# A softplus bound on ScalarE, an earlier scan, merged x operations and a reordered head in a scan-and-FFN kernel

## What was changed

The bound on the exponential moves from VectorE to ScalarE: Exp of min(a, 17) is computed as Relu(17 - a), then Exp(17 - that). `cap` goes. The scan of the fourth hidden tile goes ahead of other work in VectorE's step; the split of the normalised x into high and low parts is one operation over both channel halves rather than two; in the head, batch 0 is loaded by one DMA, batch 1 after three more weights, and the transposition of batch 1 and the statistics of batch 2 go behind the convolution of batch 0.

```diff
-            return 64 if isinstance(n, int) and n == 0 else 32 * (n - r) + 64
+            return 32 * (n - r) + (16, 64)[r]
...
-            for g in range(4):
-                sp.dma_start(x_in[32 * g:32 * g + 32, 0, :, :], x_plain[0, 32 * g:32 * g + 32]).then_inc(d_x[0], 16)
+            sp.dma_start(x_in[:, 0, :, :], x_plain[0]).then_inc(d_x[0], 16)
...
                 if name == "w1":
                     sp.dma_start(cols[:, :], columns).then_inc(d_cols, 16)
+                if name == "B":
                     load_x(1, 1)
...
+            def below_bound(n, j):
...
+                act.wait_ge(p_dl, HD * n + j + 1)
+                act.activation(softp[:, j % 2, :], hb[:, 3 * (j % 2), :], ACT.Relu, scale=-1.0,
+                               bias=sp_b[:, j:j + 1]).then_inc(a_relu, 1)
             def exp_u(n, j):
...
-                act.wait_ge(p_dl, HD * n + j + 1)
-                act.activation(softp[:, j % 2, :], hb[:, 3 * (j % 2), :], ACT.Exp, bias=col("dl_b", j)).then_inc(a_exp, 1)
+                act.wait_ge(a_relu, HD * n + j + 1)
+                act.activation(softp[:, j % 2, :], softp[:, j % 2, :], ACT.Exp, scale=-1.0,
+                               bias=sp_b[:, HD:HD + 1]).then_inc(a_exp, 1)
             def ln_1p(n, j):
-                act.wait_ge(v_cap, HD * n + j + 1)
+                act.wait_ge(a_exp, HD * n + j + 1)
...
-            def xn_hi_of(n, r, c):
+            def xn_hi_of(n, r):
-                act.activation(xn_hi[:, c, :], mb[:, c, :] if first(n) else xnT[:, c, :], ACT.Copy).then_inc(a_xnhi, 1)
+                act.activation(xn_hi[:, :, :], mb[:, :, :] if first(n) else xnT, ACT.Copy).then_inc(a_xnhi, 1)
...
             def step(t, u):                                  # ScalarE
+                below_bound(t - 1, 0)
+                hidden_hi(t - 2, u, 3)
                 exp_u(t - 1, 0)
-                xn_hi_of(t, u, 0)
+                xn_hi_of(t, u)
                 ln_1p(t - 1, 0)
-                exp_u(t - 1, 1)
-                hidden_hi(t - 2, u, 3)
-                xn_hi_of(t, u, 1)
+                below_bound(t - 1, 1)
...
+                exp_u(t - 1, 1)
                 ln_1p(t - 1, 1)
...
                 decay(t - 1, 0)
-                exp_u(t - 1, 2)
+                below_bound(t - 1, 2)
                 ssm_out(t - 2, 1, False)
                 ssm_out(t - 2, 1, True)
-                exp_u(t - 1, 3)
+                exp_u(t - 1, 2)
+                below_bound(t - 1, 3)
                 decay(t - 1, 1)
                 ln_1p(t - 1, 2)
+                exp_u(t - 1, 3)
                 ln_1p(t - 1, 3)
...
-            def cap(n, j):
...
             def step(t, u):                                  # VectorE
+                x_aggregate(t + 1)
                 gated_B(t - 2, 3)
-                x_aggregate(t + 1)
-                cap(t - 1, 0)
-                xn_lo_of(t, 0)
                 hidden_state(t - 2, 3)
+                xn_lo_of(t)
                 x1_stats(t - 3, 1 - u)
                 delta_of(t - 1, 0)
-                cap(t - 1, 1)
-                xn_lo_of(t, 1)
...
-                    x_stats(2, 0)
...
-                cap(t - 1, 2)
...
-                cap(t - 1, 3)
...
-                transpose_x(t + 1, 1 - u)
+                if not first(t):
+                    transpose_x(t + 1, 1 - u)
...
                 x_lo_of(t, u, 1)
                 if first(t):
+                    transpose_x(1, 1)
+                    x_stats(2, 0)
                     quantise_ffn()
```

More of the change, by code:

```diff
@@ L36 @@
 ROUND_MAGIC = 1.5 * 2.0**23
-EXP_CAP = 2.0**62
+SP_BOUND = 17.0
 BIG = 3.0e38
@@ L87, in build @@
         cd_b = sb("cd_b", [P, CD])
+        sp_b = sb("sp_b", [P, HD + 1])
         g_row = sb("g_row", [P, D])
@@ L186, in build @@
         a_xn, a_xnhi, a_tap, a_xs, a_xshi = (sem(n) for n in ("a_xn", "a_xnhi", "a_tap", "a_xs", "a_xshi"))
-        a_exp, a_ln, a_decay, a_hhi = (sem(n) for n in ("a_exp", "a_ln", "a_decay", "a_hhi"))
+        a_relu, a_exp, a_ln, a_decay, a_hhi = (sem(n) for n in ("a_relu", "a_exp", "a_ln", "a_decay", "a_hhi"))
         a_s, a_shi, a_gate, a_zhi, a_x1n = (sem(n) for n in ("a_s", "a_shi", "a_gate", "a_zhi", "a_x1n"))
@@ L193, in build @@
             sem(n) for n in ("v_xst", "v_xag", "v_xnlo", "v_tap", "v_conv", "v_xslo"))
-        v_cap, v_delta, v_da, v_cum, v_gated, v_h = (
-            sem(n) for n in ("v_cap", "v_delta", "v_da", "v_cum", "v_gated", "v_h"))
+        v_spb, v_delta, v_da, v_cum, v_gated, v_h = (
+            sem(n) for n in ("v_spb", "v_delta", "v_da", "v_cum", "v_gated", "v_h"))
         v_slo, v_z, v_x1, v_x1st, v_x1ag, v_ext, v_chain = (
@@ L351, in _ @@
                     load_x1(0)
-                    sp.wait_ge(v_xnlo, CD * B)
+                    sp.wait_ge(v_xnlo, B)
                     load_x1(1)
@@ L421, in front_product @@
                 if m == 0:
-                    pe.wait_ge(v_xnlo, CD * n + CD)
+                    pe.wait_ge(v_xnlo, n + 1)
                 if not absent(n - 2):
@@ L587, in _ @@
             split_hi_of(NAMES[0][0])
+            def below_bound(n, j):
+                if absent(n):
+                    return
+                if first(n):
+                    act.wait_ge(v_wlo, 2)
+                    act.wait_ge(v_spb, 2)
+                act.wait_ge(p_dl, HD * n + j + 1)
+                act.activation(softp[:, j % 2, :], hb[:, 3 * (j % 2), :], ACT.Relu, scale=-1.0,
+                               bias=sp_b[:, j:j + 1]).then_inc(a_relu, 1)
             def exp_u(n, j):
@@ L592, in exp_u @@
                     return
-                if isinstance(n, int) and n == 0:
-                    act.wait_ge(v_wlo, 2)
-                act.wait_ge(p_dl, HD * n + j + 1)
-                act.activation(softp[:, j % 2, :], hb[:, 3 * (j % 2), :], ACT.Exp, bias=col("dl_b", j)).then_inc(a_exp, 1)
+                act.wait_ge(a_relu, HD * n + j + 1)
+                act.activation(softp[:, j % 2, :], softp[:, j % 2, :], ACT.Exp, scale=-1.0,
+                               bias=sp_b[:, HD:HD + 1]).then_inc(a_exp, 1)
             def ln_1p(n, j):
@@ L621, in normalise_x @@
                 act.wait_ge(g_xnorm, n + 1)
-                wait(act, v_xnlo, CD * n)
+                wait(act, v_xnlo, n)
                 for i in range(TT):
@@ L631, in xn_hi_of @@
                 if first(n):
-                    act.wait_ge(p_xT, CD * n + c + 1)
+                    act.wait_ge(p_xT, CD)
                 else:
@@ L828, in _ @@
             x_aggregate(0)
+            dve.memset(sp_b[:, HD:HD + 1], SP_BOUND).then_inc(v_spb, 1)
+            dve.wait_ge(d_cols, 16)
+            dve.tensor_scalar(sp_b[:, 0:HD], cols[:, col_at["dl_b"]:col_at["dl_b"] + HD], -1.0, SP_BOUND,
+                              ALU.mult, ALU.add).then_inc(v_spb, 1)
             def split_weight(k, name):
@@ L938, in reduce_running, with xn_lo_of @@
                 dve.tensor_reduce(ext[:, k, :], run[:, :, :].rearrange("p t d -> p d t"), AX.X, op).then_inc(v_reduced, 1)
-            def xn_lo_of(n, c):
+            def xn_lo_of(n):
                 if absent(n):
                     return
-                dve.wait_ge(a_xnhi, CD * n + c + 1)
-                dve.tensor_tensor(xn_lo[:, c, :], mb[:, c, :] if first(n) else xnT[:, c, :], raw_f32(xn_hi[:, c, :]), ALU.subtract).then_inc(v_xnlo, 1)
+                dve.wait_ge(a_xnhi, n + 1)
+                dve.tensor_tensor(xn_lo[:, :, :], mb[:, :, :] if first(n) else xnT, raw_f32(xn_hi[:, :, :]),
+                                  ALU.subtract).then_inc(v_xnlo, 1)
             def transpose_x(n, r):
```

## The computation

```python
def attn(x):                                   # x: layernorm of the input
    x = silu(depthwise_conv(lin(x, w1)))       # 3 taps along the tokens
    x_delta = softplus(lin(x, dl_w, dl_b))
    A_bar = exp(-x_delta * lin(x, A_w, A_b))
    A_cum = cumprod(A_bar, axis=1)
    h = cumsum(lin(x, B_w, B_b) * A_cum, axis=1)
    ssm_out = lin(h, C_w, C_b) + lin(x, D_w, D_b)
    return ssm_out + lin(ssm_out * silu(lin(ssm_out, w2)), w3)
x = x + attn(layernorm(x))
x = x + ffn(layernorm(x))   # quantised: divides by the max of |xn| over the whole tensor
```

## Where the time went without the edit

| what | value |
|---|---|
| median of 3 runs | 1298.25 us |
| profiled execution: time, span | 1298.69 us, 1296.9 us |
| busy in the span: PE, DVE, ACT, POOL | 1215.7, 1254.2, 937.3, 540.6 us |
| busy from 600 to 800 us: PE, DVE, ACT, POOL | 198.75, 200.00, 146.42, 83.90 us |
| one step: starts of two successive `transpose_x` | 599.40 and 634.06 us |
| mean granted TensorE clock of the span | 0.984 |

### One profiled run, no edit

One profiled execution on the slowest core, in us unless ns is written; L12 is line 12 of the kernel. 1 busy time (PEld: TensorE's weight loads), 2 busy tenths in 40 slices (PEclk: granted clock), 3 DMA queues, 4 the chain that ended last, 5 costly groups with the idle time before them and its releaser, 6 DMA issues. The chain is left out here.

```text
span 1296.9 us, 20059 instructions
## 1 busy us (share of the span) xinstructions
PE 1215.7 (94%) x6029; PEld 1012.5 (78%) x6029; DVE 1254.2 (97%) x2031; ACT 937.3 (72%) x1560; POOL 540.6 (42%) x520
## 2 busy tenths in 40 slices
PE   3899999999999999999999999999999999967776
PEld 2688888888888888888888888888888888757775
DVE  6989999999999999999999999999999999979998
ACT  5667777777777777777777777777777776657884
POOL 1234434434443444334433434444444433326666
PEclk8899999999999999999999999999999999988999
DMA  6212122222212222212112212212222111134884
GB/s 174 70 33 66 50 62 62 62 61 62 65 49 65 65 65 65 65 50 63 53 60 62 61 62 61 64 53 61 65 65 65 49 46 53 39 125 160 281 261 162
DMA packets 103718, 102.47 MB, mean 79 GB/s; under 512 B 12288, under 2 KB 95232, under 8 KB 103680
## 3 DMA queue, kind: packets, MB, share of 16 engines
q1 hardware_dynamic: 103680, 102.02, 26.0%
HBM read 53.09 MB, written 32.63 MB: 66 GB/s over the span
## 5 line engine op out<-in xcount | busy, mean ns | idle before, releaser
L1201 POOL TENSOR_TENSOR h_lo<-temps,h_hi 128x512 fp32r<-128x512 f32 x128 | 216.5, 1701 | 229.1 <-ACT h_hi L616 229.1
L1209 POOL TENSOR_TENSOR z_lo<-z_buf,z_hi 128x512 fp32r<-128x512 f32 x64 | 82.0, 1300 | 226.9 <-ACT z_hi L683 226.9
L896 DVE TENSOR_TENSOR_SCAN temps<-temps 128x512 f32<-128x512 f32 x128 | 165.7, 1295 | 0.1
L916 DVE TENSOR_TENSOR_SCAN temps<-temps 128x512 f32<-128x512 f32 x128 | 154.8, 1209 | 0.0
L608 ACT ACTIVATE temps<-temps 128x512 f32<-128x512 f32 x128 | 80.6, 630 | 62.3 <-DVE temps L896 59.4
L602 ACT ACTIVATE temps<-temps 128x512 f32<-128x512 f32 x128 | 77.0, 627 | 63.9 <-DVE temps L871 63.7
L384 PE MATMUL hidden_banks<-xs_hi,dl_hi 128*128 128x512 f32 x256 | 102.2, 399 | 12.6 <-DVE xs_lo L972 11.0
L1187 POOL TENSOR_SCALAR x_tmp<-x_mv 128x4 f32<-128x4 f32 x32 | 27.4, 856 | 201.0 <-DVE x_mv L1012 201.0
L450 PE MATMUL misc_banks<-h_hi,C_hi 128*128 128x512 f32 x256 | 103.5, 404 | 5.5 <-POOL h_lo L1201 5.5
L616 ACT ACTIVATE h_hi<-temps 128x512 fp32r<-128x512 f32 x128 | 77.0, 624 | 36.3 <-DVE temps L916 36.3
L386 PE MATMUL hidden_banks<-xs_hi,dl_lo 128*128 128x512 f32 x256 | 102.2, 399 | 0.0
(11 more groups left out here) (205 smaller groups left out, 3820.8 us busy)
## 6 DMA issues: line engine op xcount, KB each, us to landing
x_in<-x SPq DMA_DIRECT2D x128, 128.0 KB, 2.6
x_res<-x SPq DMA_DIRECT2D x32, 512.0 KB, 3.5
xn<-x_in SPq DMA_DIRECT2D x496, 32.0 KB, 1.9
x_scratch<-x SPq DMA_DIRECT2D x30, 516.0 KB, 2.7
temps<-x_scratch SPq DMA_DIRECT2D x12, 516.0 KB, 4.9
out<-temps SPq DMA_DIRECT2D x12, 512.0 KB, 4.0
out<-x SPq DMA_DIRECT2D x6, 512.0 KB, 3.2
runs<-x_scratch SPq DMA_DIRECT2D x4, 516.0 KB, 4.5
```

Source lines behind the costliest of these rows:

```text
L896: dve.tensor_tensor_scan(out=cumul[:, j % 2, :], data0=delta[:, j % 2, :], data1=delta[:, j % 2, :], initial=0.0, op0=ALU.add, op1=ALU.byp ...
L916: dve.tensor_tensor_scan(out=hsum[:, j % 2, :], data0=gated[:, j % 2, :], data1=gated[:, j % 2, :], initial=0.0, op0=ALU.add, op1=ALU.bypa ...
L1201: pool.tensor_tensor(h_lo[:, r, j, :], hsum[:, j % 2, :], h_hi[:, r, j, :].bitcast(F32), ALU.subtract).then_inc(g_hlo, 1)
L1209: pool.tensor_tensor(z_lo[:, m, :], z_buf[:, m, :], z_hi[:, m, :].bitcast(F32), ALU.subtract).then_inc(g_zlo, 1)
```

## On the chip

The kernel now needs 3.9% more time.

The changed kernel takes 1349.86 us (median of 6 runs, 1347.8 to 1351.27) against 1299.36 us before in the same comparison: 1.0386 times as long, 95% interval 1.0375 to 1.0397. The change costs 50.5 us.

The account below looks back on a forecast made before the run. VectorE and TensorE were taken as both full in the steady steps, with TensorE's stream limiting VectorE's gain. Steps -6 us, head +2.5 us and drain -1 us summed to -4.5 us: 1294 us, range 1284 to 1303.

Parts of the forecast that it names:

- The earlier scan and a less loaded VectorE should close: Steady step: TensorE's wait for the fourth tile's low part, some 0.4 us, closes; counted 0.2 us per step, -6 us.
- Four caps, 2.4 us per step, come off VectorE.: Steady step, VectorE: four caps of 0.611 us each go, 2.4 us per step.
- ScalarE's longer list brings the gate to the edge of what the next product waits for.: Steady step, ScalarE between second state output and gate: an added Exp and Relu, about 1.1 us more.
- the strongest way to the slower side: Steady step: late gate makes the first product wait 0.3 us beyond the closed hole's gain, 1308 us; slower had chance 0.19.
- The head, +2.5 us.: Before step 2's products: batch 1's transposition starts some 3.5 us later, VectorE saves about 1.5 us; +2.5 us.
- The drain, -1 us.: End of the kernel: the last caps leave a chain of waits, -1 us.

## Looking back

### Why the prediction was wrong

It forecast 1294 us, 4.5 us faster, in a range of 1284 to 1303 us; measured are 1349.86 us, 50.5 us slower. **The main cause is the new order of the lists of VectorE and ScalarE, not the work that was moved.** The change puts the scan of the fourth hidden tile early and the split of x right behind it, while on ScalarE the high part of x now stands behind the cast of that scan's result. So VectorE sends its result to ScalarE and waits at once for something that ScalarE does after receiving it: cast, Exp and split, 2.26 us in which VectorE, which was full before, does nothing. The step grows by 1.6 us, from 34.66 to 36.27 us; 1.3 us of this are holes that the wait tears into TensorE's stream (1.76 against 0.46 us a step). Shown from both sides: with one operation that waits for nothing moved between scan and split the kernel took 1314.42 us, 35.4 us less; with this order and the merged split alone put into the kernel before it took 1356.91 us, 58 us more. The head accounts for another 7 us (with the old head put back besides, 1314.42 us became 1307.07 us), and a wider distance between TensorE's matmuls for the last 0.3 us of each step.

The Trainium skill states in "PSUM — Partial Sum Buffer" (Engine vs sequencer instructions) that the queues of ScalarE and VectorE are strict FIFO, first in and first out. The trace agrees: statistics that needed nothing of ScalarE stood behind the waiting split for the whole 2.26 us.

Point by point:

- *"The earlier scan and a less loaded VectorE should close" TensorE's hole of about 0.4 us per step, 0.2 us net: the step that failed.* It put the waits of VectorE's own new list at nothing. The hole did close (the waits for GpSimd's low part fell from 5.5 to 0.9 us in the span). But the prediction walked through TensorE's list and ScalarE's tail and never through VectorE's own new list, where the early scan opened a wait of 2.26 us, more than five times as long. VectorE had been full, and the 1.3 us a step that the change took off it do not cover that wait. The net gain was not there even without most of it: with the statistics moved and the head put back TensorE's holes were 0.45 us a step, as before the change, since the wait for the gate took the place of the one that closed.
- *Four caps, 2.4 us per step, come off VectorE.* Mis-sized. By the busy time of 600 to 800 us and the length of a step, VectorE was busy 34.66 us of each step and is now busy 33.40 us (184.15 / 200 x 36.27): 1.3 us. From their starts to those of the operations behind them the four caps of one step had taken 2.16 us (0.79, 0.69, 0.33 and 0.35 us), as the records of successive operations overlap. Two of them, recorded with 0.87 and 0.77 us, had started while GpSimd's 128x512 subtraction ran; the others took 0.42 and 0.43 us. The waits for GpSimd passed to other operations: the scan of the fourth tile went from 1.21 to 1.58 us, and the merged split takes 1.76 us where two halves took 1.36 us.
- *ScalarE's longer list brings the gate to the edge of what the next product waits for.* The mechanism is there: TensorE waits 0.86 us per step for the gate. Most of that belongs to the round trip: with the statistics moved and ScalarE's list unchanged the wait is 0.2 us. It is no main cause: with the Relus left out the kernel still took 1339.44 us. The 1308 us given for the strongest way to the slower side priced this one alone.
- *The head, +2.5 us.* It was 8.1 us where step 2's products begin (63.90 against 55.81 us) and 7.0 us by the third transposition. The late transposition and its DMAs of 10.33 us were foreseen; missed was the other edit, the load of batch 1 behind three more weights: its statistics wait 8.77 us and stand ahead of the split that the first product needs. With this load alone put back the kernel took 1346.39 us, 3.5 us less, and step 2's products began 3.1 us later than before the change: near the 2.5 us counted for what was foreseen.
- *The drain, -1 us.* Behind the last transposition the kernel came out 0.3 us longer; one more split waits its 2.26 us there.

With the statistics moved and the head put back, the kernel with Relu bound and early scan took 1307.07 us, 0.6% more than before, with a step of 34.97 us. These last 0.3 us a step are no wait: TensorE's holes are as large as before, but its 512-column matmuls start 0.2335 us apart instead of 0.2312 us, 132 times a step, at a granted clock of 1.00 in both. Why they do was not isolated. Moving the split of x ahead of the cast on ScalarE removed the wait at the split entirely and gave 1320.7 us, a step of 35.15 us with a new wait, for the state output: the gain from a shorter list on VectorE was never seen.

### What to carry to other kernels

An engine's list is a chain: for each operation that is moved up, write down what now stands behind it and what that waits for. If the operation behind needs a second engine that first handles the moved one's result, the first engine idles for the whole round trip, and one operation that waits for nothing, put between, wins much of it back (35 us here; 0.96 of the 2.26 us remained). When a step has two engines full, the most that a shorter list can bring is the other engine's holes, but what a new wait can cost has no such limit; and an operation's mean time can hold waits for a neighbour that do not leave with it.

### What the runs showed of the hardware

VectorE and GpSimd can hold each other up, operation by operation. The merged split of x takes 1.19 us where it starts first; started while GpSimd's 128x512 subtraction ran, it took 1.76 us with the change and 2.06 us with the new order put into the kernel before, and in both it ended 1.08 to 1.09 us after GpSimd's ended (618.28 and 617.05 us). It goes the other way too: with the split of x moved ahead of the cast on ScalarE, it started first, and GpSimd's operation on 4 columns, 0.19 us in the step shown of the change, took 1.07 us and ended when VectorE's did.

```profile
632.67 1.19 DVE L954 TENSOR_TENSOR xn_lo<-xn,xn_hi 128x1024 fp32r<-128x1024 f32 x1
```

```profile
632.85 1.07 POOL L1182 TENSOR_SCALAR x_tmp<-x_mv 128x4 f32<-128x4 f32 x1
```

The Trainium skill calls the port pair that these two engines share an exclusive lock, held for the whole instruction, in "SBUF — State Buffer" (SBUF: two separate sides). The trace agrees for the pairs above: their times are those of one operation behind the other, not of two that share. It does not for every recorded time on GpSimd. In the kernel before, VectorE's low part of the state output, with two inputs from SBUF, took its usual 0.69 us while a GpSimd operation on 4 columns was running, by its recorded times:

```profile
630.30 1.01 POOL L1191 TENSOR_TENSOR x<-x_tmp,neg_half 128x4 f32<-128x4 f32 x1
```

```profile
630.84 0.69 DVE L924 TENSOR_TENSOR s_lo<-s_buf,s_hi 128x512 fp32r<-128x512 f32 x1
```

Two dependent ACTIVATEs in a row cost ScalarE more than two independent ones. In the changed kernel Relu, Exp and Ln of tile 1, each of which needs the one ahead of it, start 0.71 and 0.75 us apart (617.99, 618.70 and 619.45 us). Behind a Relu an independent operation starts after 0.57 us (628.77 to 629.34 us), behind an Exp after 0.61 us (628.16 to 628.77 us). The dependence costs 0.14 us each time.

The distance of matmuls of one shape can differ at the same granted clock. From 400 to 800 us, at 1.00 in both kernels, the 512-column matmuls that stream the convolved x start 0.2309 us apart before and 0.2338 us apart with the change; those that stream the hidden state start 0.2326 us apart in both. The reason is open.
